# A decoder layer on eight cores: GpSimd's clears behind the first normalisation, all of x loaded first, zero matmuls in TensorE's early gaps, a new order

### Which function is being tuned?

```python
x = x + attn(layernorm(x), w_qkv, b_qkv, w_fc, b_fc)
#     rope over the head index, softmax(q k^T / sqrt(8)) v in each sequence of 64, out @ w_fc + b_fc
x = x + xattn(layernorm(x), ctx, ctx)
#     q * rs, with rs_t = 0.9 * rs_{t-1} + ctx_t * ctx_t
x = x + ffn(layernorm(x), W1, b1, W2, b2, expert_W, expert_b)
#     h = relu(x W1 + b1); sel = argmax(h W2 + b2) over 8 experts; out = x expert_W[sel] + expert_b[sel]
```

### What was edited?

GpSimd runs `shift_room` and `eb_room` after the first `norm1`, and does `ffn_room` and `root(1, 2)`, `root(1, 3)` at other places. The loads of X tiles 2 and 3 are issued before those of lower_sb and b_cut. DVE takes the statistics of tiles 2 and 3 before `norm1(1)`. TensorE has one zero matmul more at each of four places. PSUM banks are handed out anew, and from there on the stages of the four tiles stand in another order on DVE, ScalarE and TensorE. The work itself is the same, except for the added zero matmuls. Two buffers (run_a, run_b) are declared and not used.

```diff
 BANKS = {
-    "rs": (2,),
-    "xq": (0, 1, 4, 5),
-    "k": (2, 3, 0, 6),
+    "rs": (4,),
+    "xq": (0, 1, 2, 5),
+    "k": (3, 4, 3, 1),
...
@@ sync
             sp.dma_start(b_sb[0:1, :], row(b_qkv[0:2 * P])).then_inc(b_in, 16)
+            sp.dma_start(X[:, 2, :], x_t[2]).then_inc(x_in[2], 16)
+            sp.dma_start(X[:, 3, :], x_t[3]).then_inc(x_in[3], 16)
             sp.dma_start(lower_sb[:, :], lower).then_inc(lower_in, 16)
             sp.dma_start(b_cut[:, 0:CUT_QK], cut(b_qkv[0:2 * P], CUT_QK)).then_inc(cut_in, 16)
             sp.dma_start(b_cut[:, CUT_QK:], cut(b_fc, CUT - CUT_QK)).then_inc(cut_in, 16)
-            sp.dma_start(X[:, 2, :], x_t[2]).then_inc(x_in[2], 16)
-            sp.dma_start(X[:, 3, :], x_t[3]).then_inc(x_in[3], 16)
...
@@ gpsimd
             pool.wait_ge(S["mean1"], 1)
             root(1, 0)
+            pool.wait_ge(S["norm1"], 1)
             shift_room(0)
             eb_room(0)
             pool.wait_ge(S["mean1"], 2)
             root(1, 1)
+            pool.wait_ge(S["mean1"], 3)
+            root(1, 2)
...
             b_lowest(0)
-            ffn_room(0)
-            pool.wait_ge(S["mean1"], 3)
-            root(1, 2)
             pool.wait_ge(S["mean1"], 4)
             root(1, 3)
+            ffn_room(0)
...
@@ vector
             mean(1, 1)
-            dve.wait_ge(S["root1"], 2)
-            norm1(1)
             dve.wait_ge(x_in[2], 16)
             stats(1, 2)
...
             mean(1, 3)
+            dve.wait_ge(S["root1"], 2)
+            norm1(1)
+            dve.wait_ge(S["root1"], 3)
+            norm1(2)
...
@@ tensor
             turn_x(0)
-            warm(banks[1], 2)
+            warm(banks[1], 3)
             pe.wait_ge(w_in, 16)
             pe.wait_ge(b_in, 16)
             pe.wait_ge(S["copy_xT"], 1)
             project_qv(0)
-            warm(banks[1], 3)
+            warm(banks[1], 4)
             pe.wait_ge(S["norm1"], 2)
             turn_x(1)
+            warm(banks[2], 1)
+            pe.wait_ge(S["norm1"], 3)
+            turn_x(2)
             project_k(0)
             pe.wait_ge(S["copy_xT"], 2)
+            project_k(1)
             project_qv(1)
             pe.wait_ge(S["lo_q"], 1)
             turn_parts(0, 0)
             pe.wait_ge(S["lo_k"], 1)
             turn_parts(1, 0)
-            project_k(1)
-            pe.wait_ge(S["norm1"], 3)
-            turn_x(2)
             pe.wait_ge(S["norm1"], 4)
             turn_x(3)
+            pe.wait_ge(S["lo_k"], 2)
+            turn_parts(1, 1)
...
             warm(banks[6], 9)
             pe.wait_ge(S["divide_b"], 4)
             turn_att(3)
-            warm(banks[6], 2)
+            warm(banks[6], 3)
             pe.wait_ge(S["norm3"], 1)
...
```

More of the change, by code:

```diff
@@ L43 @@
 BANKS = {
-    "rs": (2,),
-    "xq": (0, 1, 4, 5),
-    "k": (2, 3, 0, 6),
[L47 to L54, removed]
+    "rs": (4,),
+    "xq": (0, 1, 2, 5),
+    "k": (3, 4, 3, 1),
+    "s0": (6, 6, 0, 7),
+    "s1": (7, 7, 1, 6),
+    "e0": (0, 2, 3, 0),
+    "e1": (4, 3, 4, 7),
+    "c": (5, 1, 2, 3),
+    "d": (6, 7, 1, 6),
+    "y0": (4, 2, 0, 4),
+    "y1": (0, 5, 3, 7),
 }
@@ L140, in decoder_layer @@
         O = sb("O", [P, tiles, P])
+        run_a = sb("run_a", [P, tiles, P])
+        run_b = sb("run_b", [P, tiles, P])
         x_in = [sem(f"x_in{t}") for t in range(tiles)]
@@ L146, in decoder_layer @@
         S = {n: sem("s_" + n) for n in (
-            "turn_x project_qv project_k turn_q turn_k scores1 turn_max0 turn_max1 scores_T0 subtract0 "
-            "scores_T1 subtract1 weigh_low turn_att project_out sum_decay turn_x3 hidden experts1 logits "
+            "turn_x project_qv project_k turn_q turn_k scores1 scores_T0 turn_max1 turn_max0 scores_T1 "
+            "subtract0 subtract1 weigh_low turn_att project_out sum_decay turn_x3 hidden experts1 logits "
             "experts0 sum_late still_room mx_room stats1 mean1 norm1 lo_v lo_q lo_k copy_kT maximum0 maximum1 "
@@ L151, in decoder_layer @@
             "pick1 pick2 pick3 pick4 add3_sum copy_id copy_xT hi_v hi_q hi_k copy_qT square_ctx copy_mT0 "
-            "copy_mT1 high0 exp0 exp1 high1 copy_attT copy_rs copy_x3T relu scale_late b_room b_sb_room preset "
-            "v_room run_room v_ones root1 shift_room eb_room b_above0 b_rest1 b_above1 b_lowest ffn_room "
+            "copy_mT1 high0 exp0 exp1 high1 copy_attT copy_rs copy_x3T relu scale_late b_sb_room v_room preset "
+            "b_room v_ones run_room root1 shift_room eb_room b_above0 b_rest1 b_above1 b_lowest ffn_room "
             "eb_above0 eb_rest1 eb_above1 eb_lowest low1p root2 root3 pair_sum late_sum add3 half0 half1 "
@@ L306, in add3 @@
                 g.tensor_tensor(O[:, t, :], mine[:, t, 0, :], mine[:, t, 1, :], ALU.add).then_inc(S["add3"], 1)
+            b_sb_room(0)
+            v_room(0)
+            preset(0)
             b_room(0)
-            b_sb_room(0)
-            preset(0)
-            v_room(0)
+            v_ones(0)
             run_room(0)
-            v_ones(0)
             pool.wait_ge(S["mean1"], 1)
             root(1, 0)
+            pool.wait_ge(S["norm1"], 1)
             shift_room(0)
@@ L343, in _ @@
             low(1, 0)
-            pool.wait_ge(S["exp1"], 2)
+            pool.wait_ge(S["high1"], 2)
             low(1, 1)
@@ L357, in _ @@
             root(3, 1)
+            pool.wait_ge(S["mean3"], 3)
+            root(3, 2)
             pool.wait_ge(S["mean2"], 4)
             root(2, 3)
-            pool.wait_ge(S["mean3"], 3)
-            root(3, 2)
             pool.wait_ge(S["mean3"], 4)
@@ L367, in _ @@
             late_sum(0)
+            pool.wait_ge(S["pick3"], 1)
             pool.wait_ge(S["late_sum"], 1)
-            pool.wait_ge(S["pick3"], 1)
             add3(0)
@@ L514, in _ @@
             lo_k(0)
-            dve.wait_ge(S["root1"], 3)
-            norm1(2)
             dve.wait_ge(S["root1"], 4)
             norm1(3)
+            dve.wait_ge(S["hi_k"], 2)
+            lo_k(1)
             dve.wait_ge(S["turn_k"], 1)
             copy_kT(0)
-            dve.wait_ge(S["hi_q"], 2)
+            dve.wait_ge(S["turn_k"], 2)
+            copy_kT(1)
+            dve.wait_ge(S["hi_v"], 2)
             lo_v(1)
             lo_q(1)
-            dve.wait_ge(S["hi_k"], 2)
-            lo_k(1)
             dve.wait_ge(S["scores0"], 1)
             maximum(0, 0)
-            dve.wait_ge(S["turn_k"], 2)
-            copy_kT(1)
+            dve.wait_ge(S["scores1"], 1)
             maximum(1, 0)
@@ L532, in _ @@
             lo_k(2)
-            dve.wait_ge(S["hi_q"], 3)
+            dve.wait_ge(S["hi_v"], 3)
+            lo_q(2)
             lo_v(2)
-            lo_q(2)
+            dve.wait_ge(S["turn_k"], 3)
+            copy_kT(2)
+            dve.wait_ge(S["hi_v"], 4)
+            lo_q(3)
+            lo_v(3)
+            dve.wait_ge(S["hi_k"], 4)
+            lo_k(3)
             dve.wait_ge(S["scores0"], 2)
@@ L539, in _ @@
             maximum(1, 1)
[L540 to L546, removed]
+            dve.wait_ge(S["turn_k"], 4)
+            copy_kT(3)
             dve.wait_ge(S["exp0"], 1)
             low(0, 0)
-            dve.wait_ge(S["scores0"], 3)
-            maximum(0, 2)
             dve.wait_ge(S["scores1"], 3)
             maximum(1, 2)
-            dve.wait_ge(S["turn_k"], 4)
-            copy_kT(3)
-            dve.wait_ge(S["scores0"], 4)
+            maximum(0, 2)
+            dve.wait_ge(S["scores1"], 4)
+            maximum(1, 3)
             maximum(0, 3)
@@ L562, in _ @@
             divide(0)
-            maximum(1, 3)
             dve.wait_ge(S["weigh_low"], 2)
@@ L567, in _ @@
             divide(1)
-            dve.wait_ge(S["high0"], 3)
+            dve.wait_ge(S["exp0"], 3)
             low(0, 2)
@@ L571, in _ @@
             stats(2, 0)
-            dve.wait_ge(S["exp0"], 4)
+            dve.wait_ge(S["high0"], 4)
             low(0, 3)
@@ L601, in _ @@
             divide(3)
+            mean(2, 2)
             gate(1)
@@ L606, in _ @@
             add2(1)
-            mean(2, 2)
+            gate(2)
             dve.wait_ge(S["add2"], 2)
             stats(3, 1)
-            dve.wait_ge(S["mean2"], 3)
-            gate(2)
+            dve.wait_ge(S["root2"], 3)
+            dve.wait_ge(S["gate"], 3)
+            add2(2)
             dve.wait_ge(S["stats3"], 2)
             mean(3, 1)
+            dve.wait_ge(S["add2"], 3)
+            stats(3, 2)
             dve.wait_ge(S["project_out"], 4)
             stats(2, 3)
-            dve.wait_ge(S["gate"], 3)
-            dve.wait_ge(S["root2"], 3)
-            add2(2)
+            dve.wait_ge(S["stats3"], 3)
+            mean(3, 2)
             dve.wait_ge(S["stats2"], 4)
@@ L624, in _ @@
             gate(3)
-            stats(3, 2)
+            dve.wait_ge(S["root3"], 3)
+            norm3(2)
             dve.wait_ge(S["logits"], 1)
             route(0)
-            dve.wait_ge(S["stats3"], 3)
-            mean(3, 2)
             dve.wait_ge(S["route"], 1)
             reach(0)
```

(159 more changed lines are left out.)

### Where does the old version spend its time?

How to read it: one execution, slowest core, us unless ns; L and a number is a source line. 1 busy time by engine, 2 the same in 40 slices (tenths; PEclk the granted TensorE clock), 3 DMA queues, 4 the chain that set the end, 5 groups by cost and what they waited for, 6 DMA issues and landing times.

```text
span 48.1 us, 1477 instructions; the slowest of 8 cores (46.5 to 48.1 us)
## 1 busy us (share of the span) xinstructions
PE 43.7 (91%) x573; PEld 32.3 (67%) x573; DVE 34.8 (72%) x113; ACT 27.0 (56%) x75; POOL 22.2 (46%) x53
## 2 busy tenths in 40 slices
PE   1998799999999999999999999989999999999900
PEld 1763388987876886897989968939545576546600
DVE  1644436486998985935998599998999789798220
ACT  0670204429987789899999894033166359625100
POOL 5999087988000000638080040628548632897000
PEclk9999999999999999999999999999999999999999
DMA  0350413841033003229200000000000001001101
GB/s 0 96 170 28 116 32 72 150 122 33 2 61 70 7 2 75 60 57 298 82 14 0 7 0 14 7 0 0 0 0 0 0 0 54 0 0 54 54 7 54
DMA packets 5121, 2.17 MB, mean 45 GB/s; under 512 B 2009, under 2 KB 5114, under 8 KB 5114
## 3 DMA queue, kind: packets, MB, share of 16 engines
q1 hardware_dynamic: 4826, 1.81, 15.3%
q10 hardware_dynamic: 288, 0.26, 1.6%
HBM read 1.51 MB, written 0.26 MB: 37 GB/s over the span
## 4 chain that ended last, share of the span: by engine, by line
PE 71%; DVE 13%; DMA 5%; issue 3%; ACT 1%; POOL 1%; ACTq 1%; DVEq 0%
PE ps L997 14%; PE ps L903 6%; PE ps L940 6%; PE ps L924 6%; DMA X<-in_x_dram 5%; PE ps L914 4%; PE ps L950 4%; PE ps L996 4%; PE ps L946 3%; PE ps L895 3%; PE ps L959 3%; DVE att L450 2%; DVE st L401 2%; PE ps L884 2%; PE ps L982 2%
## 5 line engine op out<-in xcount | busy, mean ns | idle before, releaser
L293 POOL TENSOR_TENSOR rstd<-mv,half 128x1 f32<-128x1 f32 x12 | 6.6, 551 | 8.7 <-DVE mv L404 8.6
L884 PE MATMUL ps<-still 128*128 128x256 f16 x41 | 7.8, 348 | 1.1 <-DVE still L391 1.1
L997 PE MATMUL ps<-ew_sb,x3T 128*128 128x512 f32 x16 | 8.2, 592 | 0.0
L296 POOL TENSOR_TENSOR EL<-ET,EH 128x512 f16<-128x512 f32 x3 | 3.5, 1156 | 9.7 <-ACT EH L744 9.0
L884 PEld LDWEIGHTS ps<-still 128*128 128x128 f16 x41 | 5.0, 125 | 2.8 <-DVE still L391 1.1
L434 DVE TENSOR_REDUCE mx<-ps 128x8 f32<-128x512 f32 x8 | 5.3, 684 | 1.4 <-PE ps L924 1.4
L759 ACT ACTIVATE late<-ps,mask 128x128 f32<-128x128 f32 x15 | 4.3, 372 | 2.3 <-PE ps L997 1.4
L744 ACT ACTIVATE EH<-ps 128x512 f16<-128x512 f32 x8 | 4.8, 604 | 0.3 <-PE ps L950 0.3
L481 DVE SCALAR_TENSOR_TENSOR mine<-ps,mask,mine 128x128 f32<-128x128 f32 x13 | 4.5, 347 | 0.6 <-ACT late L759 0.4
L740 ACT ACTIVATE ET<-ps 128x512 f32<-128x512 f32 x8 | 4.7, 602 | 0.0
L438 DVE TENSOR_TENSOR EL<-ET,EH 128x512 f16<-128x512 f32 x5 | 3.4, 676 | 0.8 <-ACT ET L740 0.8
(11 more groups left out here) (104 smaller groups left out, 102.3 us busy)
## 6 DMA issues: line engine op xcount, KB each, us to landing
ew_sb<-in_L_ffn_expert_W_dram SPq DMA_DIRECT2D x1, 512.0 KB, 4.5
V<-Vn SPq DMA_DIRECT2D x8, 36.0 KB, 2.1
X<-in_x_dram SPq DMA_DIRECT2D x4, 64.0 KB, 3.2
C<-in_ctx_dram SPq DMA_DIRECT2D x1, 256.0 KB, 3.7
out_dram<-O SPq DMA_DIRECT2D x4, 64.0 KB, 1.6
w_sb<-in_L_attn_w_qkv_dram ACTq DMA_DIRECT2D x1, 192.0 KB, 4.6
late_sb<-in_late_dram SPq DMA_DIRECT2D x1, 68.0 KB, 3.4
ident<-in_early_dram ACTq DMA_DIRECT2D x1, 64.0 KB, 2.4
```

The costliest lines, as they stand in the source:

```text
L293: g.tensor_tensor(rstd[:, n - 1, t, :], mv[:, n - 1, t, 1:2], half[:, :], ALU.pow).then_inc(S[f"root{n}"], 1)
L884: mm(ps[:, 0:WARM_COLS], still[:, 0:P], still[:, :], start=True, stop=True)
L997: mm(y, x3T[:, t, :], ew_sb[:, es, :].rearrange("p e n -> p (e n)"), start=False, stop=True).then_inc(S[f"experts{half}"], 1)
```

### How long did it take before?

| what | value |
|---|---|
| time, median of 3 | 49.91 us |
| profiled execution, its own time | 49.94 us |
| its span on the slowest core (core 3) | 48.1 us |
| spans of cores 0 to 7 | 46.7, 46.8, 48.0, 48.1, 47.7, 46.6, 46.5, 46.7 us |
| busy on core 3: TensorE, DVE, ScalarE, GpSimd | 43.7, 34.8, 27.0, 22.2 us |
| chain that ended last: TensorE, DVE, DMA | 71%, 13%, 5% |
| first matmul of `scores` starts, core 3 and core 6 | 11.70 and 10.28 us |
| statistics of the third tile of x start, core 3, behind its load | 7.52 us |

### What was predicted before the run?

TensorE was taken to bound the kernel, busy 43.7 us of a 48.1 us span. 49.91 - (48.1 - 46.5) = 48.3 us, less 0.3 for x loads, plus 0.2 for zeros and reordering: 48.2 us, range 47.4 to 49.3 us.

### What happened to the run time?

Change in run time: -3.0%.

The changed kernel takes 48.45 us, the median of 4 executions (48.26, 48.41, 48.49 and 49.76), against 49.92 us (49.62 to 50.11) for the kernel before: the ratio is 0.9698, with a 95% interval of 0.9631 to 0.9765. The 49.76 us execution had one core with a span of 48.0 us beside seven of 46.1 to 46.8 us.

What follows compares the result with a forecast made beforehand.

Steps and rivals of the forecast that it cites:

- the late rise is the price of the break before the first transpose: TensorE on cores 2, 3 and 4: late full rate blamed on the break, 0.49 us on core 3, forecast to shrink to about 0.1.
- the clears slowed the normalisation: First normalisation: 0.76 us beside GpSimd's clears of shift_sb and eb_all, later ones about 0.35; moving the clears saves some 0.4 us.
- the slowest core should then end like the best of before: Whole span: if all cores rise early, the slowest ends like core 6 (46.5 us, not 48.1), giving 48.3 us.
- The 0.3 us for the earlier loads of x: Chain on fast cores through the third x tile's load, issued about 2 us earlier: 0.3 us more gain.
- the 0.2 us given back for the added zeros: TensorE: 0.2 us lost to four more zero matmuls (0.1 to 0.2 us each) and the reordering.
- The strongest way to the other side: First projection: earlier x loads delay w_sb, some core still rises late behind more zero matmuls; 50.3 us, no chance of its own.

### Why was the prediction right, and which step missed?

**The main cause.** The gain is the disappearance of cores whose TensorE came up to full rate late, at 9 to 10.5 us instead of 4 to 7 us. Such a core has a span of 47.4 to 48.5 us in all runs, the others 45.9 to 46.9 us, and the time is that of the slowest core. The kernel before had 70 late cores in 192, at least one in each of 24 executions; the changed kernel had 1 in 32. Two single edits to the kernel before show it from both sides: 18 zero matmuls instead of 16 ahead of the first transpose, with the normalisation still at 0.76 us, gave 48.56 us and no late core in 32; making GpSimd wait with its clears until the first normalisation is done, and nothing else, gave 48.54 us and 1 in 32. Measured in the same session, the kernel before took 49.76 us with 19 in 56. Two zero matmuls taken from the changed kernel, so that the break opens again, gave 49.67 us and 5 in 32.

**That the late rise is the price of the break before the first transpose** was right as to what cures it, and too simple as to which core is hit. In the kernel before, TensorE ran out of zeros at 4.66 us, at its lower level of 1.2 GHz, and waited 0.49 us on core 3 for the first normalised tile; the first projection then took 1.19 us there and 0.67 us on a core that had risen. But core 7 of the same execution had a longer break, and the first transpose behind it already ran at the full rate (0.30 us, against 0.45 on core 3):

```profile
1.06 3.60 PE L884 MATMUL ps<-still 128*128 128x256 f16 x16 [1.06 <-DVE still L391]
5.25 0.30 PE L891 MATMUL ps<-ident,xn 128*128 128x128 f32 x1 [0.60 <-DVE xn L407]
```

In the changed kernel it is the other way about: core 3 has no break at all and is still at the lower level at 6.41 us (0.63 us for the bias matmuls, against 0.38 at the full rate), while core 7, with a break of 0.39 us, has risen by 5.86 us. So a core's own break does not tell when it rises; what the break changes is how often a core is late, counted over many executions. Other zero matmuls count too. With the clears put back into the changed kernel the break was 0.3 to 0.7 us again, but one more zero matmul stood at each of three places behind it, and only 2 cores of 32 were late; with these three gone as well it was 32 of 96. Two of them added to the kernel before brought it from 51 late cores of 136 to 6 of 48. So the closed break (1 late core in 32 with the wait alone) and the three added zeros (2 in 32) are each nearly enough by themselves. Why one core of an execution is late and another is not stays open. The Trainium skill, in "TensorE: Matmul & The Clock Gate", Part 1, "What's actually happening", says that the clock gate judges activity over windows which run freely and don't start with the kernel. The trace agrees in that TensorE rose at different times on the eight cores under identical instructions; no run here observed such a window itself.

**That the clears slowed the normalisation** was right: 0.76 us with GpSimd clearing beside it, 0.35 us with the wait as the only edit, on every core read. The Trainium skill's "GPSIMD Engine Reference", "1. Specifications", has GpSimd share its SBUF interfaces with VectorE, and contention with some VectorE instructions as the result; the two durations agree with it, though no row shows in which mode the normalisation ran. The slow normalisation cost nothing as such: with 18 zero matmuls it stayed slow and the time was 48.56 us.

**That the slowest core should then end like the best of before, 49.91 - (48.1 - 46.5) = 48.3 us,** was right within 0.15 us: 48.45 us. Core 6 with its 46.5 us was one of the quicker cores, though; in the three executions of the changed kernel without a late core the slowest of the eight took 46.4, 46.6 and 46.7 us.

**The 0.3 us for the earlier loads of x** was the step that missed, by its size. The wait was there: on four of the five cores of the kernel before that rise in time the chain to the first `scores` passes through a load of x that lands between 7.4 and 8.0 us, as on core 0:

```profile
4.56 3.38 DMA X<-in_x_dram
```

On core 6 it passes through GpSimd's list instead. The change removed that wait; the statistics of the third tile start at 5.55 us on core 2, against 7.52 us on core 3 before. But TensorE's own list took its place, because it now holds the third transpose and more projections ahead of the first `scores`. These start at 9.82 to 10.40 us on the eight cores after, and started at 10.21 to 10.46 us on those five before. Here is what stands ahead of them on core 2 after:

```profile
9.78 0.40 PE L916 MATMUL ps<-id,parts 128*128 128x128 f16 x4
10.39 0.68 PE L926 MATMUL ps<-qkT 32*64 32x64 f16 x26 [0.22 <-DVE qkT L433]
```

They wait for a copy on DVE, not for x. With the clears and the early zeros as before, so that the loads and the new order stood almost alone, the cores that are not late took 46.29 us on average against 46.39: 0.1 us, where 0.3 was forecast. Two zero matmuls added to the kernel before cost 0.1 us of it again (46.49 us), and with everything in place the changed kernel's cores average 46.39 us, what they did before. So the loads, the order and the added zeros together came to nothing. Without the 0.3 us, and with the 0.2 us given back for the added zeros, the sum would have been 48.5 us.

**The strongest way to the other side,** that earlier x loads delay w_sb until some core rises late again, did not happen in the profiled execution, where the first projection started at 5.35 to 5.86 us on the eight cores against 5.80 to 6.04 us before. One core in 32 was late all the same; no trace of that execution exists, so why it was late stays open. That execution took 49.76 us, 0.5 us less than the 50.3 us forecast for this case.

### What carries over to other kernels?

Where several cores run the same program and the slowest counts, look at the spans of all cores over several executions before looking for work to save: two groups with a gap are a sign that something is won or lost by chance. Here it was TensorE's rise, and the cheap cure is to make the opening zero matmuls last until the first real operand is surely there; two more of them, some 0.4 us of useless work, gave 1.2 us (49.76 to 48.56 us). Count late cores and not only medians, since with eight cores even 1 late core in 8 (6 of 48) left the median at 49.93 us.

### What did the runs show of the hardware that was not expected?

- The granted clock of the rows reads 1.00 in stretches where TensorE plainly runs at its lower level: from 0 to 11.70 us on core 3 of the kernel before, with the first projection at 1.19 us there and 0.67 us on core 6. The level had to be read from the durations of like matmuls.
- TensorE can come up to its full rate while it has no work. On core 7 of the kernel before, the 16 zeros took 3.60 us, as on the cores that were late, and the next matmul, 0.6 us later, took 0.30 us, the full-rate time; the rise fell into the break or the last moment before it.
- Once TensorE had risen, a break of this size did it no harm. With the clears put back into the changed kernel, core 2 had finished the 16 zeros in 3.26 us instead of 3.60, so it was up already; it then had the longest break of that execution, and still ran its projection in 0.67 us:

```profile
1.06 3.26 PE L885 MATMUL ps<-still 128*128 128x256 f16 x16 [1.06 <-DVE still L393]
...
4.98 0.30 PE L892 MATMUL ps<-ident,xn 128*128 128x128 f32 x1 [0.66 <-DVE xn L409]
...
5.73 0.67 PE L904 MATMUL ps<-w_sb,xT 128*128 128x256 f32 x2
```

- Zero matmuls added behind a break repaired much of it although the break itself stayed as long: two of them added to the kernel before took it from 51 late cores of 136 to 6 of 48.
